# Gathering the first half of the next expert's down weights ahead, through the last quarter of the second weight slot

### Which function is being tuned?

```python
xn = layernorm(x)
q, k, v = split(xn @ w_qkv.T + b_qkv)
att = softmax(q @ k.T / sqrt(2048)) @ v @ w_out.T + b_out
h = rmsnorm(xn) * rms_weight
p, e = top_k(softmax(h @ router_w), 2)               # 8 experts, p normalised
moe = sum of p[j] * (silu(h @ w_gate[e[j]]) * (h @ w_up[e[j]])) @ w_down[e[j]]
sh = silu(h @ sw_gate) * (h @ sw_up) @ sw_down
out = x + att + moe + sh
```

### Which lines change?

`gu` grows by 32 KB per partition, and `dn` is now its end, at the same address. In the last tile of an expert a new gather (`dn_ahead`) brings the first half of the next expert's down weights into slot 1's last chunk; in each tile but the first and the last a new copy (`next_down`) moves that half to `dn` at a switch and copies `dn`'s first half onto itself otherwise. An expert with a single tile still has that half gathered straight into `dn`. The second down half is gathered as before, but issued ahead of the first. The second gate chunk is gathered in an expert's second tile instead of its first. The V load (`vv`) stands behind the down gathers of tile `TL - 1` instead of ahead of them. The order of columns that the transpose of h needs is made by permuted reads of PSUM in ScalarE's Silu and VectorE's product; both now write runs of 64 elements.

```diff
-        gu = at("gu", 0, [128, 2 * SLOT], BF16)
+        gu = at("gu", 0, [128, 2 * SLOT + 8 * D], BF16)
+        dn = gu[:, 2 * SLOT:2 * SLOT + 8 * D]
         part_of = lambda k, c: gu[:, k * SLOT + c * 8192:k * SLOT + (c + 1) * 8192]
...
-        dn = at("dn", 128, [128, 8 * D], BF16)
...
                     elif i >= TS:
                         te.wait_ge(s_ldd[h], 16 * (i - TS + 2))
+                        if TS < i < TL and h == 0:
+                            te.wait_ge(s_cd, i - TS)
                     for c in range(4):
...
+                ve.tensor_scalar(fd[0][:, :], it[:, :], 1.0, None, op0=ALU.is_equal)
+                for k in (1, 2):
+                    ve.tensor_scalar(fc[k][:, :], it[:, :], 1.0 + k, None, op0=ALU.is_lt)
+                    ve.tensor_scalar(fd[k][:, :], it[:, :], 1.0 + k, None, op0=ALU.is_equal)
+                ve.tensor_scalar(dv[:, :], lst[:, :], -1.0, 1.0, op0=ALU.mult, op1=ALU.add)
...
+                ve.tensor_mul(only[:, :], eq[:, :], lst[:, :])
+                ve.tensor_mul(more[:, :], eq[:, :], dv[:, :])
+                ve.tensor_mul(pw[0][:, :], eq[:, :], kfs[:, 296:335])
...
+                ve.tensor_add(fd[0][:, :], fd[0][:, :], only[:, :])
+                for k in (1, 2):
+                    ve.tensor_mul(fc[k][:, :], fc[k][:, :], lst[:, :])
+                ve.tensor_scalar(same[:, :], more[:, :], -1.0, 1.0, op0=ALU.mult, op1=ALU.add)
+                ve.tensor_mul(dv[:, 0:NS - 1], lst[:, 0:NS - 1], more[:, 1:NS])
+                ve.memset(dv[:, NS - 1:NS], 0.0)
+                ve.drain()
+                ve.tensor_mul(pw[1][:, :], same[:, :], kfs[:, 296:335])
+                for k in (1, 2):
+                    ve.tensor_add(fd[k][:, :], fd[k][:, :], fc[k][:, :])
+                ve.drain()
                 for k in range(2):
...
-                    ve.scalar_tensor_tensor(gidx[:, c * NS:(c + 1) * NS], (eq, eq, fc[0], fc[1])[c][:, :], -OFF,
+                    ve.scalar_tensor_tensor(gidx[:, c * NS:(c + 1) * NS], (eq, fd[0], fd[1], fd[2])[c][:, :], -OFF,
                                             rw[c % 2][:, :], op0=ALU.mult, op1=ALU.add)
-                for h in range(2):
-                    ve.scalar_tensor_tensor(didx[:, h * NS:(h + 1) * NS], eq[:, :], -OFF, rd[h][:, :],
+                for k, (valid, row) in enumerate(((only, rd[0]), (eq, rd[1]), (dv, rw[0]))):
+                    ve.scalar_tensor_tensor(didx[:, k * NS:(k + 1) * NS], valid[:, :], -OFF, row[:, :],
                                             op0=ALU.mult, op1=ALU.add)
                 ve.drain().then_inc(s_tab, 1)
 
...
-                ve.tensor_tensor(hb[i % 2][:, :].rearrange("t (j p) -> t p j", p=128)[:, 64 * n:64 * n + 64, :],
-                                 sil[:, n * 512:(n + 1) * 512].rearrange("t (p j) -> t p j", j=8),
-                                 bank(psA, 2 + n).rearrange("t (p j) -> t p j", j=8), op=ALU.mult).then_inc(s_h, 1)
+                ve.tensor_tensor(v3(hb[i % 2], 8)[:, :, 64 * n:64 * n + 64],
+                                 sil[:, n * 512:(n + 1) * 512].rearrange("t (j p) -> t j p", j=8),
+                                 bank(psA, 2 + n).rearrange("t (p j) -> t j p", j=8), op=ALU.mult).then_inc(s_h, 1)
+
+            def next_down(i, from_at):
+
+
+                ve.wait_ge(s_dh, i)
+                ve.wait_ge(s_ldn, 16 * (i - TS))
+                ve.wait_ge(s_ldd[0], 16 * (i - TS + 1))
+                ve.tensor_copy(dn[:, 0:8192], gu[:, bass.ds(from_at + (2 * SLOT - 8192), 8192)]).then_inc(s_cd, 1)
 
...
                 ve.wait_ge(s_ld[c], 16 * (i - TS))
+                if c == 3 and i > TS + 1:
+                    ve.wait_ge(s_ldn, 16 * (i - 1 - TS))
                 ve.tensor_copy(part_of(0, c), gu[:, bass.ds(at_slot + c * 8192, 8192)]).then_inc(s_cp, 1)
...
                     next_chunk(i + 1, 3, at_slot)
+                    for reg in temporaries(first) + [reg]:
+                        ve.free_register(reg)
+                if TS < i < TL:
+                    t = i - TS
+                    first = nc.next_id()
+                    reg = ve.alloc_register(f"down_of_{i}")
+                    ve.reg_mov(reg, ((words[2 + t // 20] >> (t % 20)) & 1) * 8192)
+                    from_at = ve.snap(reg, donate=True, min_val=0, max_val=8192)
+                    next_down(i, from_at)
                     for reg in temporaries(first) + [reg]:
                         ve.free_register(reg)
                 if i > 0:
...
-                    sc.activation(sil[:, n * 512:(n + 1) * 512], bank(psA, n), AF.Silu).then_inc(s_sil, 1)
+                    sc.activation(sil[:, n * 512:(n + 1) * 512].rearrange("t (j p) -> t j p", j=8),
+                                  bank(psA, n).rearrange("t (p j) -> t j p", j=8), AF.Silu).then_inc(s_sil, 1)
...
                 else:
                     gp.wait_ge(s_cp, 4 * (t - 1) + c + 1)
+                    if c == 3 and t >= 2:
+                        gp.wait_ge(s_ldn, 16 * (t - 1))
+                        gp.wait_ge(s_cd, t - 1)
                 gp.indirect_dma_start(out=part_of(1, c), out_offset=None, in_=wg_rows if c < 2 else wu_rows,
                                       in_offset=bass.IndirectOffsetOnAxis(ap=gidx[:, c * NS + t:c * NS + t + 1], axis=0),
                                       bounds_check=top_w, oob_is_err=False).then_inc(s_ld[c], 16)
 
+            def dn_ahead(i):
+                t = i - TS
+                gp.wait_ge(s_ld[3], 16 * (t + 2))
+                if t > 0:
+                    gp.wait_ge(s_cd, t)
+                gp.wait_ge(s_cp, 4 * t + 4)
+                gp.indirect_dma_start(out=part_of(1, 3), out_offset=None, in_=wd_rows,
+                                      in_offset=bass.IndirectOffsetOnAxis(ap=didx[:, 2 * NS + t:2 * NS + t + 1],
+                                                                          axis=0),
+                                      bounds_check=top_w, oob_is_err=False).then_inc(s_ldn, 16)
+
             def dn_half(i, h):
-                if h == 0:
+                if h == 1:
+                    gp.wait_ge(s_dmm, 4 * i)
+                elif i in (TS, TL):
                     gp.wait_ge(s_dh, i)
                 else:
-                    gp.wait_ge(s_dmm, 4 * i)
+                    gp.wait_ge(s_cd, i - TS)
                 if i == TS:
                     load_down(h, i_wd[0, :, :])
                 else:
@@ -1036,17 +1093,24 @@
                 if i < TL - 1:
                     for c in range(4):
                         ahead(i + 1, c)
-                elif i == TL - 1:
+                if i == TS:
+                    dn_half(i, 0)
+                if i >= TS:
+                    dn_half(i, 1)
+                    if i < TL - 1:
+                        dn_ahead(i)
+                if i > TS:
+                    dn_half(i, 0)
+                if i == TL - 1:
                     gp.wait_ge(s_cp, 4 * (TL - TS))
+                    gp.wait_ge(s_ldn, 16 * (NS - 2))
+                    gp.wait_ge(s_cd, NS - 2)
                     for b in range(NBK - 3, NBK):
                         gp.wait_ge(s_st[b % 3], st_need(b))
                     for c in range(4):
                         gp.dma_start(out=vv[:, c * 8192:(c + 1) * 8192],
                                      in_=d_V[:, 4 * c:4 * c + 4, :].rearrange("p t d -> p (t d)")
                                      ).then_inc(s_vv, 16)
-                if i >= TS:
-                    dn_half(i, 0)
-                    dn_half(i, 1)
```

More of the change, by code:

```diff
@@ L157, in build_nc @@
         s_ldd = [S(f"dn_in{h}") for h in range(2)]
+        s_ldn = S("next_dn_in")
+        s_cd = S("dn_copied")
         s_smm = S("score_mm")
@@ L210, in build_nc @@
         gidx = small("p", "gidx", [128, 4 * NS], I32)
-        slw = small("p", "slw", [128, 2], I32)
-        didx = small("p", "didx", [128, 2 * NS], I32)
+        slw = small("p", "slw", [128, 4], I32)
+        didx = small("p", "didx", [128, 3 * NS], I32)
         sidx = small("p", "sidx", [128, NS], I32)
@@ L272, in build_nc @@
         lst = small("r", "lst", [128, NS], F32)
[L273 to L276, removed]
+        fc = [None] + [small("r", f"fc{i}", [128, NS], F32) for i in (1, 2)]
+        fd = [small("r", f"fd{i}", [128, NS], F32) for i in range(3)]
+        only = small("r", "only", [128, NS], F32)
+        more = small("r", "more", [128, NS], F32)
+        same = small("r", "same", [128, NS], F32)
+        dv = small("r", "dv", [128, NS], F32)
+        pw = [small("r", f"pw{i}", [128, NS], F32) for i in range(2)]
+        slf = small("r", "slf", [128, 4], F32)
         rd = [small("r", f"rd{i}", [128, NS], F32) for i in range(2)]
@@ L592, in tables @@
                 ve.tensor_tensor(lst[:, 0:NS - 1], te_t[:, 1:NS], te_t[:, 0:NS - 1], op=ALU.subtract)
-                ve.memset(lst[:, NS - 1:NS], 0.0)
+                ve.memset(lst[:, NS - 1:NS], 1.0)
                 ve.drain()
@@ L600, in tables @@
```

(16 more changed lines are left out.)

### What does the profiler show before the change?

One profiled execution on the slowest core, in us unless ns is written; L12 is line 12 of the kernel. 1 busy time (PEld: TensorE's weight loads), 2 busy tenths in 40 slices (PEclk: granted clock), 3 DMA queues, 4 the chain that ended last, 5 costly groups with the idle time before them and its releaser, 6 DMA issues.

```text
span 3019.3 us, 32404 instructions; the slowest of 8 cores (2928.4 to 3019.3 us)
## 1 busy us (share of the span) xinstructions
PE 2604.0 (86%) x12451; PEld 1166.7 (39%) x12451; DVE 1177.4 (39%) x1209; ACT 250.8 (8%) x291; POOL 519.4 (17%) x380
## 2 busy tenths in 40 slices
PE   4799396998599999999887878888878894999999
PEld 1345142443344444444333333333323341444444
DVE  0344110012001223333455556555555672444545
ACT  0244110010000000000000000000000000000000
POOL 1000000002200000000233433333423450101111
PEclk7899698999699999999998989889989997999999
DMA  9976989955125627664999998899997657767776
GB/s 176 188 206 143 158 150 191 197 164 58 36 91 122 150 60 133 139 132 93 176 195 175 187 176 174 173 190 188 185 189 156 150 112 257 222 225 245 226 218 209
DMA packets 418327, 499.41 MB, mean 165 GB/s; under 512 B 319344, under 2 KB 360448, under 8 KB 397952
## 3 DMA queue, kind: packets, MB, share of 16 engines
q0 software_dynamic: 72272, 217.76, 37.5%
q1 hardware_dynamic: 292864, 141.16, 22.7%
q10 hardware_dynamic: 53040, 138.43, 14.7%
HBM read 1222.49 MB, written 141.60 MB: 452 GB/s over the span
## 4 chain that ended last, share of the span: by engine, by line
PE 65%; DMA 18%; another core or an unknown queue 4%; SPq 4%; issue 4%; DVE 3%; POOL 2%; DVEq 0%; POOLq 0%
PE psA L389 15%; PE psB L363 13%; PE psA L363 13%; DMA dn<-w_down,didx 9%; PE psB L411 8%; PE psB L449 7%; PE psA L435 7%; DMA gu<-w_up,gidx 6%; SPq L1090 4%; DVE hb L701 2%; DMA rgb<-w_qkv 1%; DVE gu L728 1%; DMA dn<-w_down 1%; POOL gu L1001 1%
## 5 line engine op out<-in xcount | busy, mean ns | idle before, releaser
L389 PE MATMUL psA<-gu,tokT 128*128 128x512 bf16 x3520 | 768.5, 379 | 0.0
L411 PE MATMUL psB<-dn,hT 128*128 128x512 bf16 x1760 | 461.0, 427 | 228.5 <-DMA dn<-w_down,didx 166.3
L389 PEld LDWEIGHTS psA<-gu,tokT 128*128 128x128 bf16 x3520 | 344.4, 98 | 415.4
L728 DVE COPY gu<-gu 128x8192 bf16 x152 | 355.0, 2339 | 258.3 <-PE psA L389 145.6
L411 PEld LDWEIGHTS psB<-dn,hT 128*128 128x128 bf16 x1760 | 187.2, 108 | 497.1 <-issue 337.5
L701 DVE TENSOR_TENSOR hb<-sil,psA 128x512 bf16<-128x512 bf16 x110 | 258.7, 2540 | 240.7 <-PE psA L389 240.7
L710 DVE COPY yb<-psB 128x512 f32<-128x512 f32 x220 | 147.6, 692 | 200.8 <-PE psB L411 195.0
L435 PE MATMUL psA<-xT,tokT 128*128 128x512 bf16 x1024 | 223.6, 379 | 0.0
L449 PE MATMUL psB<-vv,PT 128*128 128x512 bf16 x1024 | 223.5, 379 | 0.0
L1001 POOL DMA_INDIRECT gu<-w_gate,gidx x76 | 183.3, 2412 | 220.2 <-DVE gu L728 166.6
L363 PE MATMUL psA<-xT,lu 128*128 128x512 bf16 x512 | 118.3, 394 | 73.6 <-DMA xT<-xn_d 46.1
(11 more groups left out here) (157 smaller groups left out, 1466.2 us busy)
## 6 DMA issues: line engine op xcount, KB each, us to landing
y_d<-yb ACTq DMA_DIRECT2D x78, 512.0 KB
ysh_d<-yb ACTq DMA_DIRECT2D x32, 512.0 KB
pre<-x SPq DMA_DIRECT2D x16, 1024.0 KB, 4.8
ysh<-ysh_d SPq DMA_DIRECT2D x16, 1024.0 KB
out<-pre ACTq DMA_DIRECT2D x64, 256.0 KB, 8.7
lu<-w_qkv POOLq DMA_DIRECT2D x7, 2048.0 KB, 30.3
xch<-x ACTq DMA_DIRECT2D x13, 1024.0 KB, 9.6
A_d<-ev ACTq DMA_DIRECT2D x16, 512.0 KB, 7.9
```

Of the source, the lines that this page charges most:

```text
L389: last = te.matmul(bank(psA, 2 * part + n), tokT[i % 3][:, k * 128:(k + 1) * 128], gu[:, o:o + 512], start=(k == 0), stop=(k == 15))
L411: last = te.matmul(bank(psB, c), hT[i % 2][:, k * 128:(k + 1) * 128], dn[:, o:o + 512], start=(k == 0), stop=(k == 7))
L728: ve.tensor_copy(part_of(0, c), gu[:, bass.ds(at_slot + c * 8192, 8192)]).then_inc(s_cp, 1)
```

### What were the times without the change?

| | |
|---|---|
| median of 3 executions | 3020.85 us (2994.61 to 3028.76) |
| profiled execution: time, span | 3020.85 us, 3019.3 us |
| spans of the 8 cores | 2928.4 to 3019.3 us |
| TensorE busy | 2604.0 us (86%) |
| VectorE busy | 1177.4 us (39%) |
| GpSimd busy | 519.4 us (17%) |
| software DMA queue (all gathers, casting loads) | 37.5% of 16 engines' span |
| chain that ended last | PE 65%, DMA 18% (dn<-w_down,didx 9%, gu<-w_up,gidx 6%) |

### What did the forecast say?

The loads of the next expert's weights were taken to set the routed stage's time, with DMA engines 0.93 busy. Sum: 3021 - 29 (switches) - 5 (last switch) - 10 (V load) - 4 (product) = 2973 us, range 2938 to 3010.

### What happened to the run time?

Run time went up by 8.5%.

The kernel takes 3319.42 us (median of 12 executions, 3248.53 to 3389.64) against 3016.98 us before (12 executions, 2994.61 to 3045.79). The ratio is 1.085, 95% interval 1.078 to 1.092: 8.5% slower, where 1.6% faster was forecast. Sums are made with the ratios, and one per cent is some 30 us.

The account below looks back on a forecast made before the run.

Parts of the forecast that it names:

- no cost by itself: Each routed tile: a 2.3 us VectorE copy and an idle gather are added, claimed free since VectorE has room.
- Fewer gathers at once: First tile after an expert switch: two gathers of 4 MB asked for instead of four, bytes unchanged.
- The bound: Four routed stretches: mean DMA share 0.93 leaves at most 58 us; half taken, 29 us, plus 5 from the last switch.
- The product: Product, twice a tile: permuted reads shorten it from 2540 ns; on the chain only at some tiles, 4 us gained.
- The V load: Behind the down gathers, it ends TensorE's 41.35 us wait, but xT's reload is then waited for: 10 us gained.
- The opposite case: VectorE waits for the gathered half before evacuating down output: 5 us in 38 tiles, some 3060 us; slower by over 1%: 0.07.

### Why was the prediction wrong?

The main cause: the change made GpSimd wait in every tile for the landing of a gather that it has just issued, with a gather that TensorE needs behind that wait, and it moved weight traffic beside the transposing transfers, where a landing took 20 to 50 us and GpSimd waited up to 71.5 us for one. Each half was shown by taking it away. With only the gather that TensorE needs issued ahead of the wait, the changed kernel was 2.0% slower than before (3077 us) instead of 8.5% (3319 us). With only the transposing transfers of the routed tiles replaced by plain copies, it was 1.3% slower (3052 us, interval -0.3 to 2.8), and GpSimd's longest wait was 17.3 us, while that edit did nothing to the kernel before (ratio 0.999). The two savings, 6.5 and 7.2 points of 8.5, overlap, as they must where the wait is as long as the landing.

- An added copy and an empty gather have "no cost by itself". This step failed, and it cost most. With all waits, copies and empty gathers added, but no traffic moved, the kernel was 5.2% slower than before (3163 us), and with the new layout of h alone (the permuted reads of PSUM) 1.6% faster (2961 us): 6.7%, some 200 us. The prediction said itself that a gather queued behind others holds TensorE up even when it moves nothing, but looked only at VectorE's free time for the added ones. It didn't follow GpSimd's order, in which `dn_ahead` waits for a landing and `dn_half(i, 0)` stands behind it.
- Fewer gathers at once. This step failed too. The prediction held that two gathers of 4 MB in the first tile after a switch, instead of four, can only help. Moving the second gate chunk alone by one tile, with the same bytes and waits, made the kernel before 5 to 8% slower (3161 to 3248 us): a transpose of h then took up to 71 us to issue (core 7), where it had taken 2.3 us at most on any core. A likely reason, not tried by itself, is that with all weights at once TensorE stood until they were in, and the transposes of h ran behind them; those of the gathered rows took up to 31.5 us to issue even then.
- The bound. The prediction took a DMA share of 0.93 as the distance to a limit and gave the changed kernel half of what was left, 34 us with the last switch. That gain never showed. After the change the share was 0.89 to 1.04 with 109 to 143 GB/s, before it 0.91 to 0.95 with 178 to 187 GB/s; with plain copies the kernel before had 0.80 to 0.86 with 179 to 194 GB/s and the same time. Packets that are held up count as busy, so the share was no measure of what could be won. The wait for down weights rose from 166 to 553 us.
- The product. It fell from 2540 to 684 ns, and the prediction took 4 us for it. With the layout alone the kernel before took 2960.6 us, ratio 0.984 (0.976 to 0.993), so some 47 us. Both products stand ahead of the copy that lets the next gathers go, so every switch starts its loads 3.7 us sooner, and what is won there is won in the chain through VectorE, GpSimd and DMA.
- The V load. From the last routed gate matmuls to the second block of scores it was 84.7 us (2502.71 to 2587.40) and is 68.8 us (2827.58 to 2896.34): the 41.35 us wait is gone, and 19.0 us of waits for xT came. 16 us came back where 10 were forecast; this step was right.
- The opposite case. The prediction named VectorE waiting in order for the gathered half, 5 us in each of 38 tiles, at some 3060 us; 38 times 5 us is 190 us, which would be some 3210 us. In the changed kernel VectorE's copies did wait 510.7 us for `w_down` gathers, but behind GpSimd's wait. With the needed gather issued first and the second gate chunk gathered in an expert's first tile again they still waited 246.5 us, and that kernel took 3063 us: close to the 3060, but by a sum that does not come out.

The layout and the V load are gains, and the gathering ahead lost more than both: with that order and the chunk back in the first tile the kernel still took 3063 us, 1.5% above before (ratio 0.995 to 1.035) and 3.1% above the layout alone. Which of the waits that are left costs that was not shown.

### What carries over to other kernels?

Where one engine issues all transfers in order, look at what each new wait stands in front of, and never let it wait for a landing ahead of a transfer that the bottleneck needs, even an empty one. Keep transposing transfers out of the time in which large gathers are in flight; spreading loads evenly can push them into it. Read a DMA share together with the bytes moved.

### What did the runs show of the hardware?

- A transposing transfer beside weight packets holds up the packets of other queues: 4 bytes took up to 2.45 us instead of 9 ns, fourteen of 16 engines finished an empty gather only after 21 us, and its own issue held SyncE's queue for up to 63.9 us (h, 128x1024), while a plain copy of the same bytes took 0.46 us to issue (39 of 39 on the slowest core). Whether it is the transposing itself or its many 256-byte packets was not told apart.
- An empty gather is not free. It costs GpSimd 0.99 us at best (19 of the 37 of `dn_ahead`, whose mean is 1.74 us) and 144 packets (37 more gathers, nearly the same bytes, 5328 more packets on q0), and it lands only when the slowest engine has come to it: 21 us after its issue in the switch shown. The page's HBM read counts it as if it were full: 1222.49 MB before and 1377.68 MB after, 37 x 4.19 MB more, while q0 moved 217.76 and 217.78 MB.
- A bf16 product of 128x512 that writes with a step of 256 bytes took 2540 ns; with a step of 32 bytes in the reads of PSUM instead and runs of 64 in the writes it took 684 ns, as long as VectorE's copies of 128x512 out of PSUM in order (685 ns). ScalarE's Silu took 594 ns with the reads in order and 595 ns with the permuted ones. The Trainium skill, SBUF — State Buffer, § Door 1: The DMA port swizzle, says that each access to a new 16-byte line pays a penalty; the slow write, a new line for every element, agrees with it. The PSUM reads with a step showed no such penalty in either engine.
